# A graph-attention layer on one core: eight accumulating DRAM tables of nodes in place of rows sorted by source window

## The chip, the cores and the metric

The kernel runs on one core of a Trainium2 chip. The metric is the device time of one execution in microseconds (us).

## What is computed

A graph has 6250 nodes with 128 features and 100,000 directed edges, each with 128 features of its own. `src` and `dst` come sorted by `dst`, so `src`, by which everything is summed, is in random order.

```python
h = jnp.maximum(_layernorm(x), 0.0)
edge_h = jnp.concatenate([h[src], edge_attr], axis=1)          # 100000 x 256
edge_m = jnp.einsum('ef,of->eo', edge_h, a)                    # 100000 x 128
edge_e = jnp.exp(-leaky_relu(edge_m @ a_2[0], 0.2))            # one weight per edge
e_rowsum = segment_sum(edge_e, src, n_nodes)                   # 0 replaced by 1e-12
h_prime = segment_sum(edge_e[:, None] * edge_m, src, n_nodes)
out = x + h_prime / e_rowsum[:, None]
```

Since h[src] is the same for all edges of a node, only two things are summed over edges: the weighted edge features (128 numbers) and the weight itself, so a summed row has 129 numbers and is stored as 132 (528 bytes). The edge's score is a node's score, looked up by `src`, plus a dot product of the edge's own features.

## The kernel before

**Tiles.** An edge tile is 128 edges, one in each partition; 8 tiles make a group, and there are 98 groups (784 tiles, the last three with few real rows). The 6250 nodes are 49 windows of 128.

**The sort.** Edges are counting-sorted by window, in five chunks of 2, 4, 4, 2 and 2 rounds (a round is 7 groups). Per chunk, VectorE (DVE) makes a one-hot of windows (`count_chunk`, L744), a running count over it (L750) and 50 products that pick each edge's rank (`rank_chunk`, L768), which TensorE (PE) sums (L614); DVE then fills a table of which window meets which sorted tile (L773 to L835).

**The feed.** For each group, SyncE (SP) loads 8 tiles of edge features (L297) and a broadcast row of the nodes' places in their windows (L303). DVE makes a one-hot of places (`start_group`, L877) and 8 dot products with an accumulated sum (L882). PE looks the node scores up with 24 small matmuls (`look_up`, L641). DVE picks the right window's score (`end_group`, L893) and forms the score (L901, L906). ScalarE (ACT) takes the exponential (L490) and scales 8 tiles of features in place (`scale_rows`, L498). GpSimd (POOL) then writes each tile with one indirect transfer to its sorted places in DRAM (`scatter_round`, L435): 784 of them, 8 a group, in a loop that waits for the group's feed and for the scatters of the same seven-group slot a round ago.

**The products.** After a chunk is in DRAM, ACT issues its loads back (L511), 8 sorted tiles at a time. For each of 133 steps of 8 pairs (window, tile), ACT makes four one-hots (L554, L558), DVE the other four (L953), PE clears three banks (L657) and does 8 float32 products of 128 x 129 (L664), and DVE adds the sums into `acc` in SBUF at a window read from the table (`add_step`, L932, L934).

**The order.** `PLAN` is a hand-written list that every engine walks: which count, rank, feed and pair stages follow one another, and how many feed groups run between the steps of a pair stage.

**The end.** DVE inverts the sums of weights (L979); ACT scales (L577), PE transposes and multiplies by the edge half of `a` (L706, L709), DVE adds the self part and x (L988, L996), and SP stores (L379). The self part, h times the node half of `a`, was computed at the start (L472 to L481) and parked in DRAM (L484).

Of the kernel before, what the change touches and what calls it, by code (L numbers as in the profile page):

```python
# [7 lines left out]
ALU = mybir.AluOpType  # L28
# [17 lines left out]
LAST_ROWS = NODES - (WINDOWS - 1) * P  # L46

# [3 lines left out]
RG = 7  # L51
RT = GT * RG
ROUNDS = -(-(COLS + 1) // RT)
TILES = ROUNDS * RT
GROUPS = ROUNDS * RG
LAST_FULL = COLS - (GROUPS - 1) * GT

CHUNKS = [2, 4, 4, 2, 2]
assert sum(CHUNKS) == ROUNDS and RT >= BUCKETS - 1
FIRST = [sum(CHUNKS[:c]) for c in range(len(CHUNKS))]  # L60

STEP_ROUND = [FIRST[c] + c for c in range(len(CHUNKS))]
STEP_ROUNDS = ROUNDS + len(CHUNKS)
STEPS = STEP_ROUNDS * RG
MAXT = max(CHUNKS) * RT

SLOTS = 2 * RG
ROW = FEAT + 4
PROB, SRC = FEAT, FEAT + 1
SPAN = 9  # L70
ACT_PAIRS = 4
BB = 10
ADD_LAG = 2
PER_BANK = 3
NO_CHECK = "the table's entries are clamped on chip"

FETCH = 5
AHEAD = 4
BLOCKS = -(-TILES // P)

PLAN = [
    ("stats",), ("count", 0), ("rank", 0), ("nodes",), ("feed", 0, 1), ("feed", 1, 1), ("feed", 2, 12),
    ("count", 1), ("rank", 1), ("feed", 14, 12), ("count", 2), ("feed", 26, 4), ("rank", 2),
    ("feed", 30, 5), ("count", 3), ("rank", 3), ("feed", 35, 7), ("count", 4), ("rank", 4), ("feed", 42, 5),
    ("pairs", 0, 0, 3, 47, 4), ("pairs", 1, 0, 5, 59, 4), ("pairs", 2, 0, 5, 79, 3),
    ("pairs", 3, 0, 1, 94, 3), ("pairs", 3, 1, 2, 97, 1), ("pairs", 3, 2, 3, 98, 0), ("pairs", 4, 0, 3, 98, 0),
]  # L90


def stretches(c, r0, r1):


    cuts = {r0, r1} | {r for r in (CHUNKS[c] - 1, CHUNKS[c]) if r0 < r < r1}
    if c == 0 and r0 == 0:
        cuts.add(1)
    cuts = sorted(cuts)
    return list(zip(cuts, cuts[1:]))  # L100


def run_feeds(engine, g0, n, feed_group):
    if n == 1:
        feed_group(g0)
    else:
        with engine.Fori(g0, g0 + n) as g:
            feed_group(g)


def run_pairs(engine, c, r0, r1, g0, per, step, feed_group):

    after = {(j + 1) * RG // per - 1: j for j in range(per)}
    for lo, hi in stretches(c, r0, r1):
        def body(r):
            for k in range(RG):
                step(c, r, k)
                if k in after:
                    feed_group(g0 - per * r0 + per * r + after[k])
        if hi - lo == 1:  # L120
            body(lo)
        else:
            with engine.Fori(lo, hi) as r:
                body(r)


def early(c):


    return 0 < c < len(CHUNKS) - 1  # L130


def hot_buffer(k):

    return 2 if k == RG - 1 else k % 2


def gnn_kernel(nc, x, src, edge_attr, a, a_2, out):
    ctx = ExitStack()
    with ctx:  # L140
# [5 lines left out]

        ordered = nc.dram_tensor("ordered_rows", [TILES * P, ROW], F32, kind="Internal").ap()
        self_part = nc.dram_tensor("self_part", [P, WINDOWS * ROW], F32, kind="Internal").ap()
        places = nc.dram_tensor("places", [TILES, P], BF16, kind="Internal").ap()


        feed = sb("feed", [P, SLOTS * GT * ROW], F32)
        back = sb("back", [P, SLOTS * GT * ROW], F32)
        acc = sb("acc", [P, (BUCKETS + SPAN - 1) * ROW], F32)
        node_id = sb("node_id", [P, BUCKETS * ROW], I16)

        table = sb("table", [65, (STEPS + ADD_LAG) * GT * 2], I32)
        hots = sb("hots", [P, 3 * GT, P], F32)  # L160
        dist = sb("dist", [P, ACT_PAIRS, P], BF16)
        place_rows = sb("place_rows", [P, RG, GT * P], BF16)
        place_hot = sb("place_hot", [P, GT * P], BF16)
        window = sb("window", [P, GT], F32)
        chosen = sb("chosen", [P, GT, BUCKETS], F32)
        score_parts = sb("score_parts", [P, 3, BUCKETS], BF16)
        score_rest = sb("score_rest", [P, BUCKETS], F32)
        src_row = sb("src_row", [P, TILES], I32)
        src16 = sb("src16", [P, TILES], I16)
        bucket = sb("bucket", [P, TILES], BF16)  # L170
        dest = sb("dest", [P, SLOTS * GT], U32)
        junk = sb("junk", [P, GT, P], F32)
        edge_w = sb("edge_w", [P, FEAT], F32)
        A2T = sb("A2T", [P, FEAT], F32)
        A1w = sb("A1w", [P, FEAT + 1], F32)
        ident = sb("ident", [P, P], F32)
        ident_bf = sb("ident_bf", [P, P], BF16)
        below = sb("below", [P, P], BF16)
        above = sb("above", [P, P], BF16)
        ones_bf = sb("ones_bf", [P, P], BF16)  # L180
        zeros = sb("zeros", [1, PER_BANK * (FEAT + 1)], BF16)
        lane = sb("lane", [P, 1], F32)
        bucket_no = sb("bucket_no", [P, BUCKETS], F32)
        bucket_no_bf = sb("bucket_no_bf", [P, BUCKETS], BF16)
        ends = sb("ends", [P, BUCKETS + 1], BF16)
        shift = sb("shift", [P, BUCKETS], F32)
        first_pair = sb("first_pair", [BUCKETS, 2], F32)
        first_pair_i = sb("first_pair_i", [BUCKETS, 1], I32)
# [4 lines left out]
        moments = sb("moments", [P, WINDOWS, 2], F32)  # L193
        eps_col = sb("eps_col", [P, 1], F32)
        rstd = sb("rstd", [P, WINDOWS], F32)
        denom = sb("denom", [P, WINDOWS], F32)
        inv = sb("inv", [P, WINDOWS], F32)
        kept = sb("kept", [P, WINDOWS], F32)
        pair_no = sb("pair_no", [P, MAXT + RT], I16)
        psum_set = sb("psum_set", [65, MAXT + RT + GT], I16)  # L200


        half = back[:, :].bitcast(BF16)
        hot = half[:, 0:BUCKETS * MAXT]
        count = half[:, BUCKETS * MAXT:2 * BUCKETS * MAXT]
        f0 = BUCKETS * MAXT
        picked = back[:, f0:f0 + BB * MAXT]
        assert f0 + (BB + 1) * MAXT <= SLOTS * GT * ROW and BUCKETS % BB == 0 and RT < MAXT
        rank_i, part_a, part_b, part_c = (picked[:, n * MAXT:(n + 1) * MAXT].bitcast(I32) for n in range(4))
        row_win, row_tile, row_wrap = (picked[0:65, n * MAXT:(n + 2) * MAXT] for n in (4, 6, 8))  # L210
        started = back[0:BUCKETS, f0 + BB * MAXT:f0 + (BB + 1) * MAXT].bitcast(BF16)

        a_sb = hots[:, 14:16, :].rearrange("p c f -> p (c f)")
        a2_row = hots[0:1, 16, :]
        ones_row = hots[0:1, 17, :]
        a2_wide = hots[:, 18, :]
        place_bf = hots[:, 0:RG, :].bitcast(BF16).rearrange("p c f -> p (c f)")[:, 0:TILES]
        placeT = hots[:, 20:24, :].bitcast(BF16).rearrange("p c f -> p (c f)")[:, 0:BLOCKS * P]
        stats = feed[:, (SLOTS * GT - 3) * ROW:(SLOTS * GT - 3) * ROW + 6 * WINDOWS]


        psum = ctx.enter_context(nc.psum_tensor("psum", [P, 8 * 512], F32))
        psum_sets = psum[:, 0:6 * 512].rearrange("p (s b f) -> p s b f", s=2, b=3)
        SCORES, RANKS = 6, 7

        def bank(b, lo, n, rows=P):
            return psum[0:rows, b * 512 + lo:b * 512 + lo + n]


        names = """x_loaded a_loaded src_loaded pool_set released landed fed vec hots_done ends_done shift_done picks_done picks_added  # L230
            started_done pairs_done table_done place_made placeT_done placeT_copied place_stored
            weights_step weights_copied stats_done mean_done var_done std_done rstd_done centred_done
            centredT_done centredT_copied self_done self_copied self_saved parts_done acc_zero
            edge_dots place_hot_done window_copied selected zed_done node_scores leaky_done prob_done tagged act_hot dve_hot dist_done
            step_done acc_done inv_done scaled_done scaledT_done scaledT_copied out_ready self_added result_done
            final_loaded stored""".split()
# [780 lines left out]
```

## Time and profile before

| | us |
|---|---|
| median of 3 runs | 1384.31 (1383.11 to 1389.89) |
| the profiled execution | 1389.95 |
| its span in the profile | 1388.2 |
| PE, DVE, ACT, POOL busy | 749.6, 889.1, 625.0, 891.7 |
| TensorE clock granted, mean | 0.671 of full speed |

The profile is one execution. The span is the time from the first to the last instruction; the profiled execution's own time is 1.75 us longer. Busy shares are averages over stages that differ; a stage is read from what its waits end on. POOL's busy time here is the time its queue spent in the indirect transfers' instructions, not the transfers' data.

### The profile page before, as it was taken

The numbers are of one execution on the slowest core, as the hardware profiler recorded it, in microseconds if no ns is written. First come the engines' busy times: TensorE is split into PE (matmuls) and PEld (weight loads), VectorE is DVE, ScalarE is ACT, GpSimd is POOL, SyncE is SP. The second block draws the span as 40 slices with busy tenths as digits, with TensorE's granted clock in tenths as the row PEclk, the third lists the DMA queues.
The fourth block names the chain that finished last, engine by engine and source line by source line (L and its number), as shares of the span: only waits on it lengthen the run. The fifth ranks groups of instructions, "written<-read, shape, count | busy, mean of one in ns | idle before, by whom it ended". The sixth has DMA issues, their size and how long they took to land.

```text
span 1388.2 us, 27531 instructions
## 1 busy us (share of the span) xinstructions
PE 749.6 (54%) x5708; PEld 629.1 (45%) x5709; DVE 889.1 (64%) x4800; ACT 625.0 (45%) x2404; POOL 891.7 (64%) x813
## 2 busy tenths in 40 slices
PE   2742114210043231416877777778776878787767
PEld 1731014100043220414666666666655666665556
DVE  7887598647768984967666655566554666532337
ACT  2675100431112132053556556575655566564556
POOL 3037897778877877877777777777777466622000
PEclk9865557555566565655567656576767687677999
DMA  8265303432233233166556767646765524503623
GB/s 245 73 210 149 111 15 109 139 125 75 63 126 121 71 115 115 51 230 190 185 164 200 227 208 217 218 138 210 223 200 185 170 93 126 151 21 143 222 63 92
DMA packets 166199, 200.94 MB, mean 145 GB/s; under 512 B 18423, under 2 KB 125014, under 8 KB 165846
## 3 DMA queue, kind: packets, MB, share of 16 engines
q1 hardware_dynamic: 126612, 90.42, 22.5%
q10 hardware_dynamic: 14402, 56.44, 12.7%
q0 software_dynamic: 25088, 53.04, 10.8%
q8 instruction: 32, 0.52, 0.2%
q14 instruction: 65, 0.53, 0.1%
HBM read 140.12 MB, written 59.70 MB: 144 GB/s over the span
## 4 chain that ended last, share of the span: by engine, by line
PE 33%; POOL 31%; issue 19%; DVE 10%; DVEq 2%; DMA 2%; ACT 1%; POOLq 0%; ACTq 0%; SPq 0%
POOL ordered_rows L435 31%; PE psum L664 24%; PE psum L657 7%; DVE acc L934 2%; DVE chosen L893 1%; DVE junk L882 1%; DVE hots L953 1%; DMA acc<-in_x 1%; PE psum L641 1%; PE psum L614 1%; DVE back L750 1%; DVEq L276 1%; DVE feed L843 1%; DVE acc L941 0%; DVEq L934 0%
## 5 line engine op out<-in xcount | busy, mean ns | idle before, releaser
L435 POOL DMA_INDIRECT ordered_rows<-feed,dest x784 | 880.9, 1124 | 366.6 <-issue 288.7
L664 PE MATMUL psum<-back,hots 128*128 x2128 | 410.7, 371 | 11.8 <-DVE hots L953 6.4
L664 PEld LDWEIGHTS psum<-back,hots 128*128 128x128 f32 x2128 | 378.3, 275 | 73.8 <-issue 73.8
L554 ACT ACTIVATE dist<-node_id,back 128x128 bf16 x532 | 169.9, 389 | 306.1 <-PE psum L664 279.9
L641 PE MATMUL psum<-score_parts,place_hot 128*128 128x50 bf16 x2352 | 101.1, 206 | 288.4 <-DVE place_hot L877 283.1
L934 DVE TENSOR_TENSOR acc<-acc,psum 128x387 f32 (+1 forms) x133 | 74.3, 559 | 261.6 <-PE psum L664 223.9
L498 ACT ACTIVATE feed<-feed (+1 forms) x784 | 239.1, 387 | 0.0
L641 PEld LDWEIGHTS psum<-score_parts,place_hot 128*128 128x128 bf16 x2352 | 94.6, 111 | 296.9 <-DVE place_hot L877 289.9
L657 PE MATMUL psum<-zeros 1*128 1x387 bf16 x399 | 117.7, 414 | 166.5 <-issue 123.7
L490 ACT ACTIVATE feed<-leaky (+2 forms) x98 | 20.4, 208 | 399.1 <-DVE leaky L906 399.1
L882 DVE SCALAR_TENSOR_TENSOR junk<-feed,edge_w 128x128 f32<-128x128 f32 x784 | 174.7, 285 | 0.1
L893 DVE SCALAR_TENSOR_TENSOR chosen<-bucket_no,window,psum 128x50 f32<-128x50 f32 x784 | 154.2, 261 | 26.5 <-PE psum L641 25.0
L953 DVE TENSOR_SCALAR hots<-node_id,back 128x128 f32 x532 | 119.3, 299 | 15.4 <-DMA back<-ordered_rows 8.2
L657 PEld LDWEIGHTS psum<-zeros 1*128 1x128 bf16 x399 | 34.1, 102 | 203.3 <-issue 162.5
L558 ACT ACTIVATE hots<-dist 128x128 f32<-128x128 bf16 x532 | 120.7, 297 | 4.2
L877 DVE TENSOR_SCALAR place_hot<-place_rows,lane 128x1024 bf16 (+1 forms) x98 | 49.1, 501 | 109.8 <-SPq L330 104.5
L614 PE MATMUL psum<-back,ident 128*128 128x112 f32 (+1 forms) x500 | 84.1, 337 | 4.2 <-DVE back L768 4.2
L614 PEld LDWEIGHTS psum<-back,ident 128*128 128x128 f32 x500 | 81.9, 217 | 5.5 <-DVE back L768 4.7
L750 DVE TENSOR_TENSOR_SCAN back<-back 128x5600 bf16<-128x5600 bf16 (+1 forms) x5 | 82.5, 16491 | 0.2
L768 DVE SCALAR_TENSOR_TENSOR back<-back,shift 128x112 f32<-128x112 bf16 (+1 forms) x250 | 75.6, 375 | 4.8 <-PE psum L614 4.0
L893 DVE DVE_READ_ACCUMULATOR chosen<-bucket_no,window,psum 128x1 f32 x784 | 63.9, 81 | 0.0
L604 PE MATMUL psum<-ends,below 128*128 128x50 bf16 x5 | 1.1, 223 | 115.3 <-DVE ends L752 115.3
(141 smaller groups left out, 493.6 us busy)
## 6 DMA issues: line engine op xcount, KB each, us to landing
back<-ordered_rows ACTq DMA_DIRECT2D x98, 528.0 KB, 4.1
feed<-in_edge_attr SPq DMA_DIRECT2D x97, 512.0 KB
place_rows<-places SPq DMA_DIRECT2D x98, 256.0 KB, 4.3
ordered_rows<-feed,dest POOLq DMA_INDIRECT x784
self_part<-acc ACTq DMA_DIRECT2D x1, 3234.0 KB, 10.9
feed<-self_part SPq DMA_DIRECT2D x1, 3234.0 KB
out<-feed SPq DMA_DIRECT2D x6, 448.0 KB
src_row<-in_src SPq DMA_DIRECT2D x1, 390.5 KB, 3.5
```

The source lines that it names most:

```text
L435: pool.indirect_dma_start(out=ordered, out_offset=bass.IndirectOffsetOnAxis(ap=dest[:, n:n + 1], axis=0), in_=feed[:, n * ROW:(n + 1) * RO ...
L498: last = act.activation(emb, emb, ACT.Copy, scale=tags[:, u, PROB:PROB + 1])
L554: act.activation(dist[:, u, :], node_id[:, bass.ds(wins[u], P)], ACT.Abs, scale=-1.0, bias=back[:, bass.ds(slots[u] + SRC, 1)]).then_inc(d ...
L558: act.activation(hots[:, hot_buffer(k) * GT + u, :], dist[:, u, :], ACT.Relu, bias=1.0, scale=-1.0).then_inc(act_hot, 1)
L614: pe.matmul(bank(RANKS, P, tiles), ident[:, :], picked[:, k * tiles:(k + 1) * tiles], start=first and k == 0, stop=k == BB - 1, skip_group ...
L641: last = pe.matmul(bank(SCORES, u * BUCKETS, BUCKETS), place_hot[:, u * P:(u + 1) * P], score_parts[:, part, :], start=part == 0, stop=par ...
L657: pe.matmul(psum_sets[:, bass.ds(S % 2, 1), b, 0:PER_BANK * (FEAT + 1)], zeros[:, 0:P], zeros[:, :], start=True, stop=False, skip_group_ch ...
L664: last = pe.matmul(psum[:, bass.ds(outs[u], FEAT + 1)], hots[:, hot_buffer(k) * GT + u, :], back[:, bass.ds(slots[u], FEAT + 1)], start=Fa ...
L882: dve.scalar_tensor_tensor(out=junk[:, u, :], in0=feed[:, bass.ds((slot * GT + u) * ROW, FEAT)], scalar=1.0, in1=edge_w[:, :], op0=ALU.mul ...
L893: dve.scalar_tensor_tensor(out=chosen[:, u, :], in0=bucket_no[:, :], scalar=window[:, u:u + 1], in1=bank(SCORES, u * BUCKETS, BUCKETS), op ...
L934: dve.tensor_tensor(sums[:, 0], sums[:, 0], new[:, 0], ALU.add).then_inc(acc_done, 1)
L953: dve.tensor_scalar(hots[:, hot_buffer(k) * GT + u, :], node_id[:, bass.ds(wins[u - ACT_PAIRS], P)], back[:, bass.ds(slots[u - ACT_PAIRS] ...
```

## The change

The sort, its tables, `PLAN` and the load back are gone. In their place:

- **Setup.** ACT zeroes eight DRAM tables of 6528 rows of 132 numbers (3.45 MB each) from an SBUF area that POOL has cleared. `src` is transposed by PE, stored to DRAM as int16 and loaded back as a broadcast row per group (`ids`). All node scores are computed before the first group, without the self product.
- **A group** (98 of them, 8 tiles). DVE makes places (L529) and their one-hot (L533) from `ids`; 8 masks `same` of which edges of the tile have the same node and are not after one another, with their counts (L538); 8 dot products as before (L546); one compare, one product and one reduction for the score of all 8 tiles (L550, L559, L566); and the row numbers `dest` (L555, L564): the first edge of a node in its tile goes to the node's row, every other edge to a dummy row of its own. ACT scales into `wemb` (L350), PE multiplies `same` with it (L428), so that the first edge's row holds the tile's sum of its node, and ACT copies it out in three pieces (L360).
- **The scatter.** POOL adds tile u of every group into table u with an indirect transfer whose operation is an addition (L293), 782 in all, each behind a wait for the previous transfer into the same table.
- **The self part** is spread over the first 49 loop groups (L342, L354, L366 on ACT, L420, L434 on PE).
- **The end.** In 7 chunks of 7 windows, SP loads all eight tables (L240), DVE adds four and POOL four (L586, L306, L589), and the rest is as before in wider operations. Two buffers of chunks are in turn; chunk c+2 is loaded when chunk c has been read.

```diff
-    def scatter_round(r, parity):
-        for k in range(RG):
-            slot = parity * RG + k
-            pool.wait_ge(fed, r * RG + k + 1)
-            if not isinstance(r, int) or r > 0:
-                pool.wait_ge(scattered[k], r * (16 * GT))
-            pool.sem_inc(released, 1)
-            for u in range(GT):
-                n = slot * GT + u
-                pool.indirect_dma_start(
-                    out=ordered, out_offset=bass.IndirectOffsetOnAxis(ap=dest[:, n:n + 1], axis=0),
-                    in_=feed[:, n * ROW:(n + 1) * ROW], in_offset=None,
-                ).then_inc(scattered[k], 16)
+    pool.memset(flat_tabs[:, 0:TROWS // P * ROW], 0.0).then_inc(vec, 1)
+    def group(g, s):
+        pool.wait_ge(evacuated, (g + 1) * len(BANK_TILES))
+        pool.wait_ge(dest_done, g + 1)
+        for u in range(n):
+            k = u % TABLES
+            if g * GT + u < TABLES:
+                pool.wait_ge(clean[k], 16)
+            else:
+                pool.wait_ge(added[k], g * (16 * GT // TABLES) + 16 * (u // TABLES))
+            pool.indirect_dma_start(
+                out=tables[k], out_offset=bass.IndirectOffsetOnAxis(ap=dest[:, s * GT + u:s * GT + u + 1], axis=0),
+                in_=sums[:, s, u, :], in_offset=None, compute_op=ALU.add,
+            ).then_inc(added[k], 16)
...
+    # ACT, between the first and the second chunk of node windows
+    for k in range(TABLES):
+        act.dma_start(tables[k].rearrange("(p w) r -> p (w r)", p=P), flat_tabs[:, 0:TROWS // P * ROW]).then_inc(clean[k], 16)
...
+    # DVE, group
+    for u in range(GT):
+        dve.scalar_tensor_tensor(out=same[:, b, u, :], in0=ids[:, s, u * P:(u + 1) * P], scalar=src8[:, b, u:u + 1],
+                                 in1=not_after[:, :], op0=ALU.is_equal, op1=ALU.mult,
+                                 accum_out=count[:, b, u:u + 1]).then_inc(same_done, 1)
...
+    # PE, group
+    last = pe.matmul(bank(3 * b + t, k * (FEAT + 1), FEAT + 1), same[:, b, u, :],
+                     wemb[:, b, u, 0:FEAT + 1], start=True, stop=True)
...
+    # SP, end
+    for k in range(TABLES):
+        rows = tables[k][c * WG * P:(c + 1) * WG * P, :].rearrange("(w p) r -> p w r", p=P)
+        sp.dma_start(tabs[:, c % TBUFS, k, :].rearrange("p (w r) -> p w r", r=ROW), rows)
```

**Where the order changes, POOL.** Before, in the loop over rounds, two waits stand ahead of 8 scatters of a group (`fed` is ACT's, `scattered0` is the slot's last turn):

```order
L431 REGISTER_ALU [waits fed]
L435 DMA ordered_rows<-feed,dest 100352x132 [waits scattered0]
L435 DMA ordered_rows<-feed,dest 100352x132 x7
L428 REGISTER_ALU
L435 DMA ordered_rows<-feed,dest 100352x132 [waits fed,scattered1]
```

In the changed kernel, the second group of tiles, with the last row of the first (`added0` to `added7` count what has landed in each table, `dest_done` is DVE's, `evacuated` ACT's):

```order
L293 DMA table<-sums,dest 6528x132 [waits clean7]
L293 DMA table<-sums,dest 6528x132 [waits added0,dest_done,evacuated]
L293 DMA table<-sums,dest 6528x132 [waits added1]
L293 DMA table<-sums,dest 6528x132 [waits added2]
L293 DMA table<-sums,dest 6528x132 [waits added3]
L293 DMA table<-sums,dest 6528x132 [waits added4]
L293 DMA table<-sums,dest 6528x132 [waits added5]
L293 DMA table<-sums,dest 6528x132 [waits added6]
L293 DMA table<-sums,dest 6528x132 [waits added7]
```

Each scatter now waits for the one eight before it to have landed; before, for one 56 or more before it.

**DVE.** Before, a feed group at the start of the program (nothing else of DVE between two such groups there):

```order
L893 SCALAR_TENSOR_TENSOR chosen,node_part<-bucket_no,window,psum 128x50 [waits window_copied,node_scores]
L893 SCALAR_TENSOR_TENSOR chosen,node_part<-bucket_no,window,psum 128x50 x7
L901 TENSOR_TENSOR zed<-node_part,edge_score 128x8 [waits leaky_done,edge_dots,selected]
L906 SCALAR_TENSOR_TENSOR leaky<-zed 128x8 [waits zed_done]
L877 TENSOR_SCALAR place_hot<-place_rows,lane 128x1024 [waits landed]
L879 CAST window<-bucket 128x8
L882 SCALAR_TENSOR_TENSOR junk,edge_score<-feed,edge_w 128x128 x8
```

In the changed kernel, the third group:

```order
L525 COPY src<-src_f 128x8
L529 TENSOR_SCALAR place<-ids 128x1024 [waits place_hot_done,ids_loaded2]
L533 TENSOR_SCALAR place_hot<-place,lane 128x1024 [waits node_scores,place_done]
L538 SCALAR_TENSOR_TENSOR same,count<-ids,src,not_after 128x128 [waits combined,src8_done]
L538 SCALAR_TENSOR_TENSOR same,count<-ids,src,not_after 128x128 x7
L546 SCALAR_TENSOR_TENSOR junk,edge_score<-emb,v_rows 128x128 [waits emb_loaded2]
L546 SCALAR_TENSOR_TENSOR junk,edge_score<-emb,v_rows 128x128 x7
L550 TENSOR_TENSOR win_hot<-bucket_no,win_f 128x400
L555 SCALAR_TENSOR_TENSOR moved<-count,away 128x8 [waits same_done]
L559 TENSOR_TENSOR picked<-psum,win_hot 128x400 [waits node_scores,win_hot_done]
L564 TENSOR_TENSOR dest<-moved,src 128x8 [waits moved_done]
L566 TENSOR_REDUCE node_part<-picked 128x8 [waits picked_done]
```

The 8 picks of 50 columns have become three wide operations, and 8 masks and the row numbers have come in; the feed's dot products stand as they stood.

## Rows read from the trace of the kernel before

**Rows 1.** The page: busy times, and the chain that ended last by engine and line
```profile
PE 749.6 (54%) x5708; PEld 629.1 (45%) x5709; DVE 889.1 (64%) x4800; ACT 625.0 (45%) x2404; POOL 891.7 (64%) x813
...
PE 33%; POOL 31%; issue 19%; DVE 10%; DVEq 2%; DMA 2%; ACT 1%; POOLq 0%; ACTq 0%; SPq 0%
```

**Rows 2.** Groups by line: busy us, mean ns, idle before and releaser
```profile
L435 POOL DMA_INDIRECT ordered_rows<-feed,dest x784 | 880.9, 1124 | 366.6 <-issue 288.7 <-ACT feed L498 77.9
L664 PE MATMUL psum<-back,hots 128*128 x2128 | 410.7, 371 | 11.8 <-DVE hots L953 6.4 <-ACT hots L558 5.3
```

**Rows 3.** POOL's timeline: start us, us, engine, line, what, idle before
```profile
88.56 1.14 POOL L435 DMA_INDIRECT ordered_rows<-feed,dest  x1 [77.02 <-ACT feed L498]
...
133.74 0.97 POOL L435 DMA_INDIRECT ordered_rows<-feed,dest  x1 [0.30 <-issue]
...
165.52 12.27 POOL L435 DMA_INDIRECT ordered_rows<-feed,dest  x1 [0.30 <-issue]
178.09 23.16 POOL L435 DMA_INDIRECT ordered_rows<-feed,dest  x1 [0.30 <-issue]
201.56 0.96 POOL L435 DMA_INDIRECT ordered_rows<-feed,dest  x1 [0.30 <-issue]
...
205.65 7.31 POOL L435 DMA_INDIRECT ordered_rows<-feed,dest  x1 [0.30 <-issue]
...
220.11 0.96 POOL L435 DMA_INDIRECT ordered_rows<-feed,dest  x1 [0.30 <-issue]
...
578.08 4.82 POOL L435 DMA_INDIRECT ordered_rows<-feed,dest  x1 [0.30 <-issue]
...
1239.16 0.96 POOL L435 DMA_INDIRECT ordered_rows<-feed,dest  x1 [22.00 <-issue]
...
1258.13 0.95 POOL L435 DMA_INDIRECT ordered_rows<-feed,dest  x1 [0.30 <-issue]
```

**Rows 4.** DVE's timeline beside the long scatters
```profile
165.15 11.81 DVE L744 TENSOR_TENSOR back<-bucket,bucket_no_bf 128x11200 bf16<-128x11200 bf16 x1
177.00 23.49 DVE L750 TENSOR_TENSOR_SCAN back<-back 128x11200 bf16<-128x11200 bf16 x1
...
201.47 18.53 DVE L768 SCALAR_TENSOR_TENSOR back<-back,shift 128x224 f32<-128x224 bf16 x50
```

**Rows 5.** Stretch 90 to 134 us: PE, PEld, DVE, ACT, POOL, clock, DMA
```profile
90.00:134.00 44.00, 11.16 (x229) 9.82 (x225) 37.90 (x333) 27.42 (x106) 33.62 (x35) 0.50 0.65 191
```

**Rows 6.** Groups by line and shape, DVE: the nearest shapes to the new ones
```profile
L882 DVE SCALAR_TENSOR_TENSOR junk<-feed,edge_w 128x128 f32<-128x128 f32 x784 | 174.7, 285 | 0.1
L877 DVE TENSOR_SCALAR place_hot<-place_rows,lane 128x1024 bf16 x66 | 32.8, 497 | 109.8 <-SPq L330 104.5
L934 DVE TENSOR_TENSOR acc<-acc,psum 128x387 f32 x91 | 50.8, 558 | 163.1 <-PE psum L664 154.4 <-issue 8.7
L932 DVE TENSOR_TENSOR acc<-acc,psum 128x774 f32 x7 | 6.7, 962 | 18.6 <-PE psum L664 18.3 <-issue 0.2
L901 DVE TENSOR_TENSOR zed<-node_part,edge_score 128x8 f32<-128x8 f32 x98 | 16.7, 170 | 4.0
```

**Rows 7.** DVE's timeline: two dot products that follow each other
```profile
667.65 0.28 DVE L882 SCALAR_TENSOR_TENSOR junk<-feed,edge_w 128x128 f32<-128x128 f32 x1
...
667.86 0.28 DVE L882 SCALAR_TENSOR_TENSOR junk<-feed,edge_w 128x128 f32<-128x128 f32 x1
```

**Rows 8.** ACT's timeline: scaling of one group
```profile
1238.20 2.43 ACT L498 ACTIVATE feed<-feed 128x128 f32<-128x128 f32 x8
```

**Rows 9.** SP's timeline at the start: issue of the loads of x
```profile
1.90 10.19 SPq L314 DMA_DIRECT2D acc<-in_x  x2
```

**Rows 10.** Stretches with heavy DMA: as Rows 5, last GB/s
```profile
85.00:90.00 5.00, 1.85 (x40) 1.72 (x41) 4.93 (x45) 3.43 (x16) 1.14 (x1) 0.50 0.95 333
```

**Rows 11.** DMA issues: KB each, median us from issue to landing
```profile
back<-ordered_rows ACTq DMA_DIRECT2D x98, 528.0 KB, 4.1
...
self_part<-acc ACTq DMA_DIRECT2D x1, 3234.0 KB, 10.9
```

**Rows 12.** POOL's timeline at the start: a clearing and a long iota
```profile
5.34 0.46 POOL L420 MEMSET feed<- 128x448 f32 x1
```

More of the change, by code:

```diff
@@ L72 @@
[L72 to L90, printed above, removed]
@@ L93, in stretches @@
[L93 to L115, printed above, removed]
-            for k in range(RG):
[L117 to L124, printed above, removed]
@@ new lines, with every_group @@
+assert LAST_GROUPS + SLOTS < GROUPS and SELF_LOOPS * SLOTS + 1 == WINDOWS
+BANK_TILES = (3, 3, 2)
+SCORES, SELF = 6, 7
+def every_group(engine, body):
+    for g in range(HEAD_GROUPS):
+        body(g, g % SLOTS, g // SLOTS, WINDOWS - 1 if g == HEAD_GROUPS - 1 else None)
+    with engine.Fori(0, SELF_LOOPS) as i:
+        for j in range(SLOTS):
+            n = HEAD_GROUPS + j
+            body(SLOTS * i + n, n % SLOTS, i + n // SLOTS, SLOTS * i + j)
+    with engine.Fori(SELF_LOOPS, LOOPS) as i:
+        for j in range(SLOTS):
+            n = HEAD_GROUPS + j
+            body(SLOTS * i + n, n % SLOTS, i + n // SLOTS, None)
+    for g in range(LAST_GROUPS, GROUPS):
+        body(g, g % SLOTS, g // SLOTS, None)
@@ L188, in gnn_kernel @@
-        first_pair_i = sb("first_pair_i", [BUCKETS, 1], I32)
+        tables = [nc.dram_tensor(f"table{k}", [TROWS, ROW], F32, kind="Internal").ap() for k in range(TABLES)]
+        src_rows = nc.dram_tensor("src_rows", [TILES, P], I16, kind="Internal").ap()
+        xs = sb("xs", [P, WINDOWS, FEAT], F32)
+        hs = sb("hs", [P, WINDOWS, FEAT], F32)
+        emb = sb("emb", [P, SLOTS, GT * FEAT], F32)
+        ids = sb("ids", [P, SLOTS, GT * P], I16)
+        place = sb("place", [P, GT * P], I16)
@@ L208, in gnn_kernel @@
[L208 to L219, printed above, removed]
+        h_now = sb("h_now", [P, P], F32)
+        hT = sb("hT", [P, P], F32)
+        denom = sb("denom", [P, WG], F32)
+        inv = sb("inv", [P, 2, WG], F32)
+        kept = sb("kept", [P, 2, WG], F32)
@@ new lines, in load_ids @@
+            def load_ids(g, s):
+                rows = src_rows[bass.ds(g * GT, GT), :].rearrange("(a t) p -> a (t p)", a=1)
+                sp.dma_start(ids[:, s, :], rows.to_broadcast([P, GT * P])).then_inc(ids_loaded[s], 16)
+            for s in range(SLOTS):
+                load_emb(s, s)
+            sp.wait_ge(srcT_copied, 7)
+            sp.dma_start(src_rows.rearrange("(b q) p -> q b p", q=BLOCK), srcT[:, :, :]).then_inc(src_stored, 16)
+            sp.wait_ge(src_stored, 16)
+            for s in range(SLOTS):
+                load_ids(s, s)
@@ new lines, in group @@
+            def group(g, s, turn, window):
+                last = isinstance(g, int) and g + SLOTS >= GROUPS
+                if not last:
+                    sp.wait_ge(scaled_done, (g + 1) * GT)
+                    if isinstance(g, int) and g + SLOTS == GROUPS - 1:
+                        sp.wait_ge(pool_set, 3)
+                    load_emb(g + SLOTS, s)
+                    sp.wait_ge(same_done, (g + 1) * GT)
+                    load_ids(g + SLOTS, s)
+                if not isinstance(g, int) or g > 0:
+                    for k in range(TABLES):
+                        sp.wait_ge(added[k], g * (16 * GT // TABLES))
+                    sp.sem_inc(freed, 1)
@@ L383, in _ @@
+            for c in range(TBUFS):
+                load_tables(c)
+            for c in range(WCHUNKS):
+                if c + TBUFS < WCHUNKS:
+                    sp.wait_ge(rows_scaled, WG * (c + 1))
+                    sp.wait_ge(x_added, c + 1)
+                    load_tables(c + TBUFS)
+                store(c)
+            sp.dma_start(out[(WINDOWS - 1) * P:NODES, :], xs[0:LAST_ROWS, WINDOWS - 1, :]).then_inc(stored, 16)
+            sp.wait_ge(stored, 16 * (WCHUNKS + 1))
         @block.gpsimd
@@ new lines, in _ @@
+            for g in range(GROUPS):
+                group(g, g % SLOTS)
+            for c in range(WCHUNKS):
+                pool.wait_ge(tabs_loaded[c % TBUFS], 16 * TABLES * (c // TBUFS + 1))
+                for k in range(HALF + 1, TABLES):
+                    if k > HALF + 1:
+                        pool.wait_ge(pair_b, (HALF - 1) * c + k - HALF - 1)
+                    pool.tensor_tensor(tabs[:, c % TBUFS, HALF, :], tabs[:, c % TBUFS, HALF, :], tabs[:, c % TBUFS, k, :], ALU.add)\
+                        .then_inc(pair_b, 1)
@@ L970, in _ @@
-            for S in range(STEPS - ADD_LAG, STEPS):
-                (first,), (others,) = load_pairs(ENGINE.DVE, S + ADD_LAG, ADD, 0, 1)
-                add_step(S, first, others)
-            dve.wait_ge(acc_done, STEPS)
-            total = acc_w[:, 0:WINDOWS, PROB]
-            done(dve.tensor_scalar(denom[:, :], total, 0.0, TINY, ALU.is_equal, ALU.mult))
-            done(dve.tensor_tensor(denom[:, :], denom[:, :], total, ALU.add))
-            dve.reciprocal(inv[:, :], denom[:, :]).then_inc(inv_done, 1)
```

1020 lines of the change are left out of this document (373 added, 647 removed).

## The prediction

> **What bounds the kernel now.** I read the page first: no engine is busy for more than two thirds of the span, and the chain that ended last is split between PE (33%), POOL (31%) and "issue" (19%) [rows 1]. So stages with different limits follow one another, and I went to the groups by line and then to the timelines. The 784 scatters of L435 are busy 880.9 us, with 289.6 us of idle time between them (366.6 less the 77.0 before the first) [rows 2, 3]. They run from 88.56 to 1259.08 us: 1170 of the 1388 us are a stretch in which POOL issues scatters almost without a pause. At the end of it two of them are 1.265 us apart (15 intervals from 1239.16 to 1258.13): 0.96 us of instruction and 0.30 us that the profile calls issue [rows 3]. 784 of these would be 992 us. The other 179 us are two things. Fourteen scatters, from the one at 165.52 to the one at 578.08, take 2.4 to 23.2 us each, 131 us together, 118 over their usual length, and each lies beside a long DVE operation of the sort: 12.27 us beside L744, 23.16 beside the scan L750, 7.31 within the 50 products of L768 [rows 3, 4]. The rest, some 60 us, are waits for the feed (22.0 us in one place [rows 3]) and small lengthenings. After the last scatter come 129 us of sorted products and the end, in which PE and DVE work in turn. So the limits are: 89 us of start, the scatters, 129 us of tail.
>
> **The change, part by part.** I cut the new time in the same three pieces.
>
> *Start.* The first scatter of table k needs table k cleared. 8 tables of 6528 rows of 528 bytes are 27.6 MB. The nearest row is the write of 3.3 MB from SBUF in 10.9 us; the stretch around it moved 333 GB/s [rows 10, 11], so 83 us. They are issued when POOL has cleared the source (6732 columns at the 0.46 us for 448 of L420 are 6.9 us after some 4 us of small work [rows 12]) and when ACT has passed the first chunk of x; the loads of x kept the queue for 10.2 us [rows 9] and DVE's own start is as before, so I put the issue at 18 us, and the last table at 18 + 83 = 101, about 105 with the other loads. The broadcast rows of `src` must pass the same 16 engines beside these very long rows; I take it that the first group gets them only when the clearing ends. From there: places and one-hot 1.0 us, look-up and the masks and dots 6, scaling 2.4 [rows 8], product and copy 2 to 3, issue and slack: about 17. First scatter at **122 us** (104 if the ids come early and only table 7 is waited for, 140 if the queue is filled worse).
>
> *Scatters.* 782 stay (two less), with the same rows of 528 bytes. What changes is the operation: they read, add and write. No row shows an accumulating transfer. From below it can't be cheaper to issue than the plain one, 0.96 + 0.30; from above nothing limits it but another 50% if a third side of every row has to be described, 1.44 + 0.30. I take the plain one, the only row of an indirect transfer there is. The waits stand ahead of each scatter instead of each eighth, but in the trace the scatter behind a wait starts after the same 0.30 us as the others [rows 3], so a satisfied wait costs nothing. The interval next to a busy DVE is what matters: from 88.56 to 133.74 us, 35 intervals average 1.291 us while DVE was busy 37.90 of 44 us with one L877 and eight L882 per 4.4 us [rows 3, 5]. The new group puts two such one-hots and sixteen such products in 10.3 us, the same share of the time, so I take **1.29 us**, and 782 x 1.29 = **1009 us**. The 118 us beside the sort's long operations go with the sort; the longest new DVE operation has 1024 columns, 0.5 us.
>
> *Is POOL still the slowest?* A group has 10.3 us. DVE: 16 products at a distance of 0.21 [rows 7] are 3.4; two one-hot operations 1.0; three wide ones at 0.56 for 387 columns, 1.7; five small ones at 0.17, 0.9 [rows 6]: **7.0 us**, 9 if the int16 places run at half speed. ACT: 2.4 for the scaling [rows 8], three copies at most 0.7 each, 0.2, and 1.2 for the self part: 5.9. PE: 24 small matmuls and 8 products at 0.19 (410.7 us for 2128 [rows 2]): 3 to 4. All of it hides beside POOL, with four slots of sums between them; if that cover goes (POOL faster than 7 us a group), DVE is next. The 133 steps of products (410.7 us of PE, and DVE's additions) vanish; all but the last chunk's, in the tail, were beside scatters anyway, so they give nothing themselves.
>
> *The wait of each scatter for the one eight before it* has 10.3 us. The loads back of 528 KB land 4.1 us after their issue [rows 11]; a scatter is 66 KB. A round trip of even twice that is hidden: nothing.
>
> *Tail.* After the last landing (3 us) 26.5 MB of tables come in, 3.78 MB a chunk. At 300 GB/s, which the loads of x in 512-byte rows made (3.1 MB in 10.2 us [rows 9]), a chunk takes 12.6 us; rows of 528 bytes at odd addresses I put at 13.5. A buffer is free when its chunk is summed: DVE's four additions of 924 columns at about 1.15 (962 ns for 774 [rows 6]), POOL's three beside them at perhaps 2 to 3, the rest 4: 13 us, plus 2 of issue, so two chunks take 28.5 us instead of 27, and with the stores 15.5 us a chunk. 17 + 6 x 15.5 + 20 for the last chunk's work and store = **130 us** (100 if only the transfer counts, 150 if POOL's additions are slow). Against 129 before: nothing won.
>
> *Sum.* 122 + 1009 + 3 + 130 + 2 outside the span = **1266 us**, against the profiled 1389.95: start +33, scatters -161, tail and landing +4. That execution was 5.6 us over the median of the runs, mostly chance, so I say 1264. Bounds of this case: 104 + 782 x 1.265 + 3 + 100 + 2 = 1198 and 140 + 782 x 1.35 + 3 + 150 + 2 = 1351, likely 1220 to 1320.
>
> **The rivals.** All meet the same point: 1384 - 1264 = 120 us over 782 scatters is 0.153 us each, or 1.2 us a group.
>
> *The addition makes the issue dearer, so the kernel is slower.* Place: L293 on POOL, nothing hides it. It decides at 0.96 + 0.15 = 1.11 us per instruction. At a fifth more (1.15) the time is 1264 + 150 = 1414; at half more 1264 + 375 = 1639. For it: an operation with three sides has more to describe. Against: the number of rows and the bytes sent are unchanged. 0.13.
>
> *DVE's two-input operations hold POOL up.* The 50 products of L768 cost the scatters beside them heavily: 11 scatters between 201.56 and 220.11 where 14.7 would fit, most of it in one of 7.31 us [rows 3, 4]. If the new runs of 16 products, which are also back to back and read two tiles of SBUF, did the same, a third of their 4.4 us a group is lost: 98 x 1.4 = 137 us, 1401, slower. Against it: L882 has that form exactly, and beside runs of 8 the interval is 1.291 [rows 3, 5]; the accumulated sum is read out between two of them. 0.07. The Trainium skill (SBUF — State Buffer, Practical consequences) says that a DVE instruction with two SBUF inputs contends with a GpSimd instruction that reads SBUF, and the holder keeps the ports for its whole instruction. By that rule, the trace agrees for L744 and L750, where scatters stood still for 12 and 23 us [rows 4]; and by it the most that short holders cost is one remainder of 0.2 us a scatter, 1264 + 156 = 1420; the 1.291 us measured beside L882 has what they did cost. The same section calls tensor_tensor harmless to descriptor writing; the row of L744 says otherwise for an indirect transfer.
>
> *The round trip of an accumulating transfer is the interval.* If landing took more than 11.5 us, POOL would wait for `added`: at 14 us, 98 x 14 + 257 = 1629. Against: 4.1 us for 528 KB. 0.04. The Trainium skill (DMA: Bandwidth & Descriptors, Two DMAs through the same engine are not ordered) reports that of two read-modify-write packets on one queue the second mostly read stale data, so such rows overlap in the engine and aren't served one by one; no row here can show that.
>
> *The gain is given back at both ends.* The 27.6 MB of clearing and 26.5 MB of reading at 200 GB/s, not 333 and 280, take 138 and 132 us in place of 83 and 94: 93 us more, and with a slow chain of the tail 1264 + 110 = 1374, within reach of no change. 0.05.
>
> *The change doesn't remove the bound* is not a rival: POOL's 782 scatters are still what the forecast counts.
>
> **How the numbers follow.** The forecast's case has 0.71 and lies at 1198 to 1351, so faster. The case at both ends has 0.05, two thirds of it still faster. The three others have 0.24. A measurement of this kernel can tell 0.5% (7 us) from no change. Faster by more than that: 0.74; within: 0.03; slower: 0.23. The range takes the forecast's likely span and goes up through the ends' case and the port's case and the first fifth of the dearer issue: 1215 to 1415, which leaves out about 0.03 below and 0.15 above.
>
> **What the profile will show.** L293 about 0.97 us with 0.30 idle, released by "issue", not by `added`: then the forecast's middle holds. Its mean over 1.11: the first rival. Single scatters of 2 us and more beside L538 and L546: the second. Idle time released by a DMA on the tables: the third. The first scatter at 104 to 140 us, the last near 1130, DVE busy about 7 us in 10.3. If DVE turns out busy all the time and POOL waits for it, my 7.0 us is wrong.

## The result, and the profile after

| | before | after |
|---|---|---|
| median | 1387.89 us (10 runs beside it) | 1699.91 us (1697.52 to 1701.01, 10 runs) |
| ratio | 1 | 1.227 (95% interval: 1.224 to 1.230) |
| first scatter starts | 88.6 us | 102.9 us |
| scatters, first start to last end | 1170.5 us for 784 | 1468.9 us for 782 |
| from there to the end of the span | 129.1 us | 125.5 us |

The kernel became slower by 312 us, against a forecast of 1264 in a range of 1215 to 1415.

The page of the changed kernel: busy times, then the chain by engine and by line.

```profile
PE 503.1 (30%) x4227; PEld 470.1 (28%) x4227; DVE 796.8 (47%) x4372; ACT 475.6 (28%) x1450; POOL 1291.8 (76%) x821
...
POOL 62%; DMA 13%; issue 13%; DVE 4%; another core or an unknown queue 4%; PE 2%; SPq 1%; ACT 0%; ACTq 0%; POOLq 0%; DVEq 0%
POOL table L293 61%; DMA table<-sums,dest 12%; DVE tabs L586 2%; PE psum L452 1%; PE psum L446 1%; POOL tabs L306 1%; DVE tabs L589 0%; SPq L240 0%; DMA tabs<-table 0%; ACTq L328 0%; DMA src_i<-in_src 0%; DVE xs L608 0%; ACT hs L324 0%; DMA ids<-src_rows 0%
```

All engines but POOL are busy for less time than before [rows 1], and the chain, which was split among stages, lies mostly in one of them now, the scatters. Its groups (busy, mean ns of one | idle time before it, releaser):

```profile
L293 POOL DMA_INDIRECT table<-sums,dest x782 | 1230.9, 1574 | 332.3 <-issue 215.4
...
L564 DVE TENSOR_TENSOR dest<-moved,src 128x8 uint32<-128x8 f32 x98 | 16.4, 168 | 718.3 <-SPq L230 718.3
...
L538 DVE SCALAR_TENSOR_TENSOR same<-ids,src,not_after 128x128 f32<-128x128 int16 x784 | 221.5, 347 | 0.0
...
L306 POOL TENSOR_TENSOR tabs<-tabs 128x924 f32<-128x924 f32 x21 | 53.2, 2531 | 57.1 <-DMA tabs<-table 56.0
L586 DVE TENSOR_TENSOR tabs<-tabs 128x924 f32<-128x924 f32 x21 | 44.0, 2093 | 69.6 <-DMA tabs<-table 69.1
```

L293 answers to L435 of [rows 2]: fewer stalls, yet the mean went from 1124 to 1574 ns. DVE waited 718 us in all, ahead of `dest`, for SP's word that a slot of sums is free, which follows the scatters. So POOL set the pace. POOL's timeline in the middle answers to [rows 3]:

```profile
804.99 1.54 POOL L293 DMA_INDIRECT table<-sums,dest  x1 [0.30 <-issue]
806.84 1.54 POOL L293 DMA_INDIRECT table<-sums,dest  x1 [0.30 <-issue]
808.68 1.54 POOL L293 DMA_INDIRECT table<-sums,dest  x1 [0.30 <-issue]
...
818.08 1.89 POOL L293 DMA_INDIRECT table<-sums,dest  x1 [0.30 <-issue]
```

The quiet scatter takes 1.54 us where it took 0.96; the 0.30 beside it is as it was. The scatter of 1.89 us stands beside DVE's L550, which runs from 817.99 for 0.57 us. 781 intervals from 102.88 to 1570.2 us average 1.879 us.

### The profile page after: what moved, and what is told of

It reads as the page before. It is cut to its first block, busy times and chain, and to the rows that moved or that the text cites. A ratio compares the mean times of both kernels' runs of the same rounds, so it can differ in the third digit from the quotient of the medians.

```text
span 1697.3 us, 19564 instructions
## 1 busy us (share of the span) xinstructions
PE 503.1 (30%) x4227; PEld 470.1 (28%) x4227; DVE 796.8 (47%) x4372; ACT 475.6 (28%) x1450; POOL 1291.8 (76%) x821
## 3 DMA queue, kind: packets, MB, share of 16 engines
q0 software_dynamic: 112608, 52.90, 33.6%
## 4 chain that ended last, share of the span: by engine, by line
POOL 62%; DMA 13%; issue 13%; DVE 4%; another core or an unknown queue 4%; PE 2%; SPq 1%; ACT 0%; ACTq 0%; POOLq 0%; DVEq 0%
POOL table L293 61%; DMA table<-sums,dest 12%; DVE tabs L586 2%; PE psum L452 1%; PE psum L446 1%; POOL tabs L306 1%; DVE tabs L589 0%; SPq L240 0%; DMA tabs<-table 0%; ACTq L328 0%; DMA src_i<-in_src 0%; DVE xs L608 0%; ACT hs L324 0%; DMA ids<-src_rows 0%
## 5 line engine op out<-in xcount | busy, mean ns | idle before, releaser
L293 POOL DMA_INDIRECT table<-sums,dest x782 | 1230.9, 1574 | 332.3 <-issue 215.4
L564 DVE TENSOR_TENSOR dest<-moved,src 128x8 uint32<-128x8 f32 x98 | 16.4, 168 | 718.3 <-SPq L230 718.3
L428 PE MATMUL psum<-wemb,same 128*128 128x129 f32 x1568 | 335.3, 401 | 9.6 <-ACT wemb L350 9.6
L428 PEld LDWEIGHTS psum<-wemb,same 128*128 128x128 f32 x1568 | 325.8, 316 | 9.9 <-issue 9.9
L350 ACT ACTIVATE wemb<-emb,wemb 128x128 f32<-128x128 f32 x784 | 239.8, 388 | 3.2
L538 DVE SCALAR_TENSOR_TENSOR same<-ids,src,not_after 128x128 f32<-128x128 int16 x784 | 221.5, 347 | 0.0
L360 ACT COPY sums<-psum 128x387 f32<-128x387 f32 (+1 forms) x294 | 130.5, 449 | 196.2 <-PE psum L428 195.7
L546 DVE SCALAR_TENSOR_TENSOR junk<-emb,v_rows 128x128 f32<-128x128 f32 x784 | 175.3, 287 | 0.0
L306 POOL TENSOR_TENSOR tabs<-tabs 128x924 f32<-128x924 f32 x21 | 53.2, 2531 | 57.1 <-DMA tabs<-table 56.0
L586 DVE TENSOR_TENSOR tabs<-tabs 128x924 f32<-128x924 f32 x21 | 44.0, 2093 | 69.6 <-DMA tabs<-table 69.1
L529 DVE TENSOR_SCALAR place<-ids 128x1024 int16<-128x1024 int16 x98 | 44.4, 453 | 49.4 <-DMA ids<-src_rows 48.9
L538 DVE DVE_READ_ACCUMULATOR same<-ids,src,not_after 128x1 f32 x784 | 63.9, 82 | 0.0
L546 DVE DVE_READ_ACCUMULATOR junk<-emb,v_rows 128x1 f32 x784 | 63.6, 81 | 0.0
L559 DVE TENSOR_TENSOR picked<-psum,win_hot 128x400 f32<-128x400 f32 x98 | 56.3, 574 | 0.0
L550 DVE TENSOR_TENSOR win_hot<-bucket_no,win_f 128x400 f32<-128x400 f32 x98 | 55.6, 568 | 0.0
L566 DVE TENSOR_REDUCE node_part<-picked 128x8 f32<-128x400 f32 x98 | 55.1, 562 | 0.0
L533 DVE TENSOR_SCALAR place_hot<-place,lane 128x1024 bf16<-128x1024 int16 x98 | 47.7, 487 | 5.5
```

Source lines behind the costliest of these rows:

```text
L293: pool.indirect_dma_start(out=tables[k], out_offset=bass.IndirectOffsetOnAxis(ap=dest[:, s * GT + u:s * GT + u + 1], axis=0), in_=sums[:, ...
L306: pool.tensor_tensor(tabs[:, c % TBUFS, HALF, :], tabs[:, c % TBUFS, HALF, :], tabs[:, c % TBUFS, k, :], ALU.add)\
L350: act.activation(wemb[:, b, u, 0:FEAT], emb[:, s, u * FEAT:(u + 1) * FEAT], ACT.Copy, scale=wemb[:, b, u, PROB:PROB + 1]).then_inc(scaled_ ...
L360: act.copy(sums[:, s, u:u + tiles, 0:FEAT + 1], bank(3 * b + t, 0, tiles * (FEAT + 1)).rearrange("p (t f) -> p t f", f=FEAT + 1))\
L428: last = pe.matmul(bank(3 * b + t, k * (FEAT + 1), FEAT + 1), same[:, b, u, :], wemb[:, b, u, 0:FEAT + 1], start=True, stop=True)
L538: dve.scalar_tensor_tensor(out=same[:, b, u, :], in0=ids[:, s, u * P:(u + 1) * P], scalar=src8[:, b, u:u + 1], in1=not_after[:, :], op0=AL ...
```

## The experiments

Theory A: an adding scatter is dearer to issue, wherever it stands. Rivals: the wait ahead of each scatter or the unrolled order (W), DVE beside it (D), the bytes (B), the round trip (R).

**e1_plain.** The scatters write and don't add; all else is equal. The tables then lack most tiles' sums, so the output is wrong, but every engine does the same work.

```diff
-                        in_=sums[:, s, u, :], in_offset=None, compute_op=ALU.add,
+                        in_=sums[:, s, u, :], in_offset=None,
```

> The changed kernel with plain scatters in place of adding ones: the operation is left out, so a table row keeps one tile's sum and the output lacks the others; waits, unrolled order, rows, sources and the work of all other engines stay. Theory A (the addition makes the issue on POOL dearer): the scatter's instruction falls from 1.57 us on average to 0.97, the interval from 1.88 to 1.29, the time by 782 x 0.59 = 460 us to about 1240. Rival W (the wait ahead of every scatter, or the order written out without a loop, makes it dear): 1.57 stays, about 1700. Rival D (DVE's two-input operations hold it up): 1.57 stays as well, since DVE does the same work.

Measured: 1239.55 us, 0.898 of the kernel before (0.892 to 0.905). The scatters' group:

```profile
L293 POOL DMA_INDIRECT table<-sums,dest x782 | 770.1, 985 | 333.2 <-issue 209.1
```

Same waits, same order, same DVE work: 985 ns instead of 1574. The idle time is unchanged (333.2 and 332.3). W and D fall. The 782 scatters take 1008 us, from 103.7 to 1111.9, where the forecast had 1009. The operation alone costs 460 us (1699.9 less 1239.6), more than the 312 us by which the kernel became slower.

**e2_add64, e3_plain64, e4_slim.** Half the rows with and without the addition; half the columns with it. All three leave out part of the sums.

```diff
# e2; e3 has the same edit and leaves compute_op=ALU.add out
-                        out=tables[k], out_offset=bass.IndirectOffsetOnAxis(ap=dest[:, s * GT + u:s * GT + u + 1], axis=0),
-                        in_=sums[:, s, u, :], in_offset=None, compute_op=ALU.add,
+                        out=tables[k], out_offset=bass.IndirectOffsetOnAxis(ap=dest[0:64, s * GT + u:s * GT + u + 1], axis=0),
+                        in_=sums[0:64, s, u, :], in_offset=None, compute_op=ALU.add,
...
# e4; eight narrow tables `slim` are made, and ACT clears them beside the others
-                        out=tables[k], out_offset=bass.IndirectOffsetOnAxis(ap=dest[:, s * GT + u:s * GT + u + 1], axis=0),
-                        in_=sums[:, s, u, :], in_offset=None, compute_op=ALU.add,
+                        out=slim[k], out_offset=bass.IndirectOffsetOnAxis(ap=dest[:, s * GT + u:s * GT + u + 1], axis=0),
+                        in_=sums[:, s, u, 0:ROW // 2], in_offset=None, compute_op=ALU.add,
```

> Adding scatters of 64 rows instead of 128, the upper half of every tile left out. Theory A1 (the extra is per row): the instruction is about half of 1.54 plus a fixed part, 0.8 to 1.1 us, and its difference to the plain one with 64 rows is half of 0.58, 0.29 us. Theory A2 (the extra is a fixed part of an adding transfer): the difference stays 0.58 us. Interval 1.1 to 1.4 if POOL still sets it, so 1100 to 1350 us in all.

> Plain scatters of 64 rows, upper half of every tile left out and no addition. Gives the fixed and the per-row part of the plain issue: if all of it is per row, 0.48 us; if half is fixed, 0.72. At 0.30 of issue beside it 8 scatters take 6.3 to 8.2 us, and DVE's 7.4 us a group should set the pace: DVE nearly always busy, 98 x 7.5 + 230 = 960 us in all.

> Adding scatters of 128 rows with 66 columns (264 bytes) into eight narrow tables of their own; the columns beyond are left out, so the output has no edge part. Theory A1 (per row): the instruction stays at 1.54 us and the time at 1700, a few us more for the second clearing. Rival B (per byte: POOL's issue waits for the data's read, add and write): it falls towards 0.8 to 1.25 us, and the time to 1150 to 1480.

One run each, so these times have no interval: 1573.8, 1194.8 and 1733.5 us. Instruction times, min/median/max in ns, e2 and e3:

```profile
L293 POOL DMA_INDIRECT table<-sums,dest x782: 1402/1406/1686, 103.6 to 1444.9; - x196
```
```profile
L293 POOL DMA_INDIRECT table<-sums,dest x782: 891/895/1147, 103.0 to 1067.6; - x196
```

And e4, from its groups:

```profile
L294 POOL DMA_INDIRECT slim<-sums,dest x782 | 1236.0, 1581 | 361.2 <-issue 217.9
```

| median ns | 64 rows | 128 rows | per row | left at 0 rows |
|---|---|---|---|---|
| plain (e3, e1) | 895 | 959 | 1.0 | 831 |
| adding (e2, after) | 1406 | 1540 | 2.1 | 1272 |

The last two columns are a line through two points, so the parts are estimates. Bytes don't count (e4: 1581 against 1574 on average), so B falls. Neither A1 nor A2 is right as I put it, and e2 came far above the 1100 to 1350 us that I expected: of the extra 581 ns at 128 rows some 440 belong to the instruction and 140 to the rows. Both sorts are mostly a price per instruction, so halving the rows of a scatter shortens its instruction by only 7 to 9%. My expectation that DVE would set the pace in e3 was a miss: 1.24 us an interval is 9.9 us a group, above DVE's 7.1. e4 is 34 us slower than the changed kernel, 29 of them at the start: its narrow tables had to be cleared too, and the first scatter starts at 131.8 us.

**e5_tab4, e6_tab2.** `TABLES = 8` becomes 4 and 2; with 2, the clearing source is smaller, each table is cleared in two transfers, and DVE makes the only addition of a chunk alone.

> The changed kernel with four tables instead of eight. An adding scatter lands 3.3 us after its issue, and with four tables its successor comes 4 x 1.88 = 7.5 us later. Theory A: no wait for `added`, the interval stays 1.88; start and tail carry half the bytes: first scatter at 102.9 less up to 40 us, tail 124 less 45 to 60, so 1700 - 95 = about 1605. Rival R (the round trip sets the interval): the interval grows to well over 1.88, released by the tables' DMA, and the time with it.

> Two tables. The successor comes 3.76 us later, near the 3.3 us of landing, so the wait becomes visible: I expect intervals of 1.9 to 2.2 us with releases by the tables' DMA, the start earlier by up to 60 and the tail shorter by 80 us: 1550 to 1800. If the landing were hidden even here, 1700 - 140 = 1560.

Measured: 1621.0 us, ratio 1.173 (1.164 to 1.182), and 1773.4 us, 1.284 (1.274 to 1.294). Four tables:

```profile
L293 POOL DMA_INDIRECT table<-sums,dest x782 | 1227.0, 1569 | 300.0 <-issue 226.7
```

Two tables:

```profile
L293 POOL DMA_INDIRECT table<-sums,dest x782 | 1213.5, 1552 | 483.5 <-DMA table<-sums,dest 282.1
```

With four, the interval is 1.87 us and no round trip is waited for: R isn't the cause in the changed kernel. Of the 79 us gained, 75 lie at the ends: first scatter at 70.7, tail 82 us. Theory A's 1605 was 16 us low. With two, the time and the interval are in the expected ranges and the mechanism of R appears: 357 waits that the tables' transfers end, 282 us together, the longest 3.3 us, and an interval of 2.11 us on average; that is more than both ends save. A landing that takes 3.3 us in the middle thus leaves too little room at a distance of two scatters (3.7 us) and enough at four (7.5 us).

**e7_dve_end.** The seven additions of table chunks all on DVE.

```diff
# POOL
-                for k in range(HALF + 1, TABLES):
...
-                    pool.tensor_tensor(tabs[:, c % TBUFS, HALF, :], tabs[:, c % TBUFS, HALF, :], tabs[:, c % TBUFS, k, :], ALU.add)\
-                        .then_inc(pair_b, 1)
+                pool.sem_inc(pair_b, 1)
...
# DVE
-                for k in range(1, HALF):
+                for k in range(1, TABLES - 1):
                     dve.tensor_tensor(tabs[:, slot, 0, :], tabs[:, slot, 0, :], tabs[:, slot, k, :], ALU.add).then_inc(pair_a, 1)
```

> All seven additions of a chunk of tables on DVE, none on POOL. In the profile of the change DVE's additions take 2.09 us each and POOL's 2.53 while they run side by side. Theory P (they hold each other up at a shared port): alone DVE's take 1.05 us, seven are 7.3 us against 3 x 2.5 + 1 before, and the tail stays within 5 us, since 27 MB of loads set it: 1700. Rival: 2.09 us is what 924 columns cost: seven are 14.6 us, and the tail grows by up to 7 x 6 = 42 us.

Measured: 1698.5 us, 1.228 (1.218 to 1.237), as the changed kernel. DVE's additions:

```profile
L582 DVE TENSOR_TENSOR tabs<-tabs 128x924 f32<-128x924 f32 x42 | 47.0, 1120 | 70.4 <-DMA tabs<-table 69.2
```

1120 ns each against 2093 on average where POOL's were in part beside them: theory P's sizes hold. In the changed kernel DVE's took 1.12 us alone and up to 2.93 beside POOL's, POOL's 2.13 alone and 2.9 beside DVE's, so splitting the additions over two engines saved nothing. The tail stayed at 126 us, but not for theory P's reason, that the loads set it. In the changed kernel DVE waited for a load once, ahead of the first chunk. The second chunk, POOL's row and then DVE's:

```profile
1601.05 7.95 POOL L306 TENSOR_TENSOR tabs<-tabs 128x924 f32<-128x924 f32 x3 [3.60 <-DMA tabs<-table]
```
```profile
1605.43 0.55 DVE L608 TENSOR_TENSOR xs<-xs,psum 128x384 f32<-128x384 f32 x1 [0.52 <-PE psum L452]
1605.90 5.23 DVE L586 TENSOR_TENSOR tabs<-tabs 128x924 f32<-128x924 f32 x3
```

The chunk had landed by 1601.05, and DVE came to it 4.9 us later, straight from the last operation of the chunk before. In the later chunks too the load was there 1.6 to 3.8 us before DVE. So the pace of the tail, 14.4 us a chunk, is that of one chain: DVE's additions, ACT's scaling, PE's products, DVE's last sum. In e7 the additions take DVE 8.0 us a chunk, in the changed kernel 6.4 to 8.6 after the first, so the tail comes out nearly the same.

**e8_scan_psum, e9_both_psum.** The forecast rested on 118 us of stalls beside DVE's sort. These two edit the kernel *before* and take the second SBUF operand away from DVE's long instructions.

```diff
+            done(dve.memset(bank(RANKS, 500, 1), 0.0))
+            done(dve.tensor_copy(bank(RANKS, 440, BUCKETS), bucket_no[:, :]))
...
-                done(dve.tensor_tensor_scan(count[:, 0:flat], hot[:, 0:flat], hot[:, 0:flat], 0.0, ALU.add, ALU.max))
+                done(dve.tensor_tensor_scan(count[:, 0:flat], hot[:, 0:flat], bank(RANKS, 500, 1).to_broadcast([P, flat]), 0.0, ALU.add, ALU.max))
# e9 also, in the compare L744
-                                  bucket_no_bf[:, :].rearrange("p (b a) -> p b a", a=1).to_broadcast(shape),
+                                  bank(RANKS, 440, BUCKETS).rearrange("p (b a) -> p b a", a=1).to_broadcast(shape),
```

> The kernel before, with the second operand of the scan L750 (the one-hots again, from SBUF) replaced by one zero in PSUM, read with a step of 0; max(sum + hot, 0) is the same sum. Theory Q (a DVE instruction holds POOL's scatter up because it reads two tiles of SBUF): the scatters beside the scan fall from 23.2 and 11.5 us to about 1, those beside the compare L744 stay at 12 and 6 us; the scatters gain about 66 us, and the time 20 to 66. Rival L (any long DVE instruction holds it up): nothing changes, 1386.

> As the run before it, and the second operand of the compare L744 (the window numbers) comes from PSUM too. Theory Q: no scatter over 8 us is left, only those within the 50 products of L768, 2 to 7 us; 98 us of waiting go, and 40 to 98 us of the time, 1290 to 1345, if nothing behind the scatters takes over. Rival L: 1386.

Measured: e8 1312.8 us, 0.947 (0.939 to 0.954); e9 1306.0 us, 0.938 (0.927 to 0.948). DVE's timeline of e9:

```profile
166.38 11.81 DVE L747 TENSOR_TENSOR back<-bucket,psum 128x11200 bf16<-128x11200 bf16 x1
178.22 23.49 DVE L753 TENSOR_TENSOR_SCAN back<-back,psum 128x11200 bf16<-128x11200 bf16 x1
```

POOL's timeline of e9, scatters beside these two instructions, and the group with its busy time and mean:

```profile
166.75 0.96 POOL L435 DMA_INDIRECT ordered_rows<-feed,dest  x1 [0.30 <-issue]
...
178.13 0.96 POOL L435 DMA_INDIRECT ordered_rows<-feed,dest  x1 [0.30 <-issue]
179.39 0.96 POOL L435 DMA_INDIRECT ordered_rows<-feed,dest  x1 [0.31 <-issue]
```

```profile
L435 POOL DMA_INDIRECT ordered_rows<-feed,dest x784 | 777.6, 992 | 397.9 <-issue 315.8
```

The DVE instructions are as long as before, to 0.01 us [rows 4], yet the scatters' mean falls from 1124 to 992 ns and the longest from 23.2 to 5.6 us. In e8 those beside the scan fell and those beside the compare stayed: here is POOL's row at the compare, long as in [rows 3], in e8:

```profile
166.60 12.27 POOL L435 DMA_INDIRECT ordered_rows<-feed,dest  x1 [0.30 <-issue]
```

So not the length of a DVE instruction but its second SBUF operand held POOL up; L falls. The scatter of 5.6 us that is left in e9 stands within the products of L768, whose operands weren't moved. e8 gained 74 us by its ratio, a little more than the 66 I had as the most. e9's further 7 us are within the intervals. Its scatters are busy for 34 us less than e8's but have 51 us more idle time before them (397.9 against 346.6); the profile of e9 is that of its longest run, 1317.3 us, so it isn't shown whether other work took over there. Both still compute the whole layer and are faster than either kernel of this case; e9 has the lowest median.

## Why the prediction was wrong

1. **The issue of a scatter** failed, and it alone. The step was "I take the plain one, the only row of an indirect transfer there is": 1.29 us an interval, 1009 us in all. The adding transfer needs 1.54 us of instruction instead of 0.96, so the interval was 1.88 and the scatters took 1469 us. This is the first rival, to which I gave 0.13. My upper bound, 1.44 us, was itself too low, and the range stopped at a fifth more than plain, though half more had stood beside it in the text. Why the adding transfer costs more to issue stays open. e1_plain shows that the step is the whole error: without the operation the time is 1239.6, inside the range and 24 us below the forecast, which is mostly the start and the tail (5 and 6). With the point of decision at 0.153 us a scatter and a price that no row showed, 0.71 for the forecast was too much.
2. **DVE beside the scatters** held. e1's interval is 1.290 against 1.291 taken from the stretch at 88 to 134 us [rows 3, 5]. A group of DVE's work, from 812.09 to the end of `picked` at 819.16, is 7.1 us (7.0), though L538 at 347 ns was dearer than L882. The second rival is out: no scatter took over 1.91 us.
3. **The wait for the one eight before**: nothing, as said (22.5 us by the profile, in the usual 0.3 us gaps). The third rival's wait is real at two tables (e6), not at eight.
4. **The stalls of the sort** went as forecast: none is left. But they could be had for themselves, in the kernel before (e8, e9).
5. **The start** came 19 us earlier than 122. The last clearing landed at 87, not at 105, since ACT issued the first at 13.0 and the stretch from there to 87 moved 411 GB/s, above the 333 of [rows 10]. The broadcast rows did come only then: SP issued them at 87.01, when the store of `src` had landed.
6. **The tail** was 125.5 us, landing included, against 133. The size was right, the account of it was not, so this was partly luck. I had the loads set the pace at 15.5 us a chunk. Measured are 14.4 us, and DVE's chain of additions and sums sets them (e7); the loads come in a few us ahead of it. DVE's first three additions of a chunk took 2.09 us on average instead of 1.15, because POOL's stood beside them, which no term had. The 300 GB/s of the tables' loads also rested on a misread row: [rows 9] has how long SP issued the loads of x, not how long their data took. From 1574 to 1668 us the transfers moved 284 GB/s.

In sum: 1266 - 19 (start) + 460 (scatters) - 8 (landing and tail) = 1699. The forecast that I named, 1264, is 2 us below that sum.

The rows that show 3 and 5: issue to landing, in KB and us, of the changed kernel.

```profile
table<-tabs ACTq DMA_DIRECT2D x8, 3366.0 KB, 42.9
tabs<-table SPq DMA_DIRECT2D x56, 462.0 KB, 6.7
...
table<-sums,dest POOLq DMA_INDIRECT x782, 3.3
...
src_rows<-srcT SPq DMA_DIRECT2D x1, 196.0 KB, 61.8
```

## What to carry to other kernels

When a change swaps one form of an instruction for another on the engine that sets the pace, and the sum turns on less than a fifth of a microsecond of it, the price of the new form is the forecast: with no row for it, both sides of that point deserve similar chances, or one small run first. Count indirect transfers, not their bytes: both forms cost mostly per instruction. And before a stage is rebuilt because GpSimd is slow in it, look at what VectorE reads while GpSimd issues its transfers; moving the second operand of two sorts of long VectorE instruction to PSUM was worth 5 to 6% here, the rebuild cost 23%. A busy time or a load rate alone doesn't say what sets a stage's pace: in the tail the loads and DVE's chain were within a few us of each other, and only the order of their rows told which came last.

## What the runs showed that was not expected

- **The adding form moves each row by itself.** Queue q0 of the changed kernel, and of e1_plain:

```profile
q0 software_dynamic: 112608, 52.90, 33.6%
```
```profile
q0 software_dynamic: 25024, 52.90, 12.2%
```

  That is 144 packets a scatter against 32, for the same bytes, and 3.8 times the DMA engines' time (33.6% of 1697 us against 12.2% of 1237). The data of an adding scatter go in 128 packets of 528 bytes, one a row, those of the plain one in 16 of 4224 bytes; with 64 rows the packets were 80 against 32. It lands 3.3 us after its issue, the plain one 2.3. That the packets are what makes the issue dear wasn't tried; 64 packets fewer (e2) took only 0.13 us off the instruction.
- **A small transfer landed only with the long ones beside it.** The store of 196 KB of `src` landed 61.8 us after its issue, while ACT's queue cleared the tables in rows of 27 KB; with four tables to clear it took 34.9 us (e5), with two 19.4 (e6). With four, the first scatter came 32 us earlier.
- **Two SBUF operands on DVE stop an indirect transfer's issue** for the whole instruction, and one SBUF with one PSUM operand doesn't (e8, e9). The Trainium skill (SBUF — State Buffer, Practical consequences) says that the former contends with GpSimd instructions that read SBUF. The runs agree, and an indirect scatter behaves as one of these: 23.2 us against the usual 0.96. Two engines' additions hold each other up as well: one of DVE's took 2093 ns on average beside POOL's and 1120 without them (the changed kernel, e7).
